# Cross-attention and NVFP4 feed-forward: half of each key tile through an fp32 copy, LN2 on VectorE, new orders

## The chip, the cores and the metric

The kernel runs on one core of a Trainium2 chip. The metric is device time in microseconds, from launch to the last write, as the median of three runs. Five engines work from queues of their own and meet at semaphores: TensorE (PE; its weight loads are shown as PEld), VectorE (DVE), ScalarE (ACT), GpSimd (POOL) and SyncE (SP), which issues the loads, key transposes and stores.

## What is computed

One decoder layer on x, 8 batches of 128 rows and 256 columns, all in fp32 precision: cross-attention with 16 heads of 128 over a context of 128 rows, then a gated feed-forward net whose weights are 4-bit codes with block scales.

```python
def reference(x, ctx, Wq, Wk, Wv, Wo, gq, gk, gate, gate_s, up, up_s, down, down_s):
    h = layernorm(x)
    q = rmsnorm(heads(h @ Wq)) * gq           # 16 heads of 128
    k = rmsnorm(heads(ctx @ Wk)) * gk
    v = heads(ctx @ Wv)
    p = softmax(q @ k.T / sqrt(128))
    x = x + concat(p @ v) @ Wo
    h = layernorm(x)
    Wg, Wu, Wd = (dequant_nvfp4(c, s) for c, s in ((gate, gate_s), (up, up_s), (down, down_s)))
    return x + (gelu_tanh(h @ Wg.T) * (h @ Wu.T)) @ Wd.T    # 2048 hidden
```

## The kernel before

fp32 precision is had from fp16: every operand is split into a high fp16 half and a low one, the rounding error, and `three` makes each product of three fp16 matmuls (high x high, low x high, high x low). ScalarE makes most high halves, VectorE most low ones (a `scalar_tensor_tensor` that subtracts the high half from the source), GpSimd a few.

Attention works on 32 tiles t (`NS`): batch t // 4, four of the 16 heads (`NG` = `HG` = 4), 128 rows. For a tile, `project_keys` fills the key bank in PSUM (one bank from tile 3 on), ScalarE squares it (`square_keys`, L584), VectorE sums the squares (`sum_keys`, L861), GpSimd takes the power -1/2 (`key_root`, L409), and VectorE scales the bank by it. Tiles 0 to 5 are scaled in fp32 (L808) and transposed by TensorE. From tile 6 on (`DMA_KEYS`) VectorE writes the scaled keys' high half in one instruction of 512 columns (`keys_natural_high`, L815) and the low half in four of 128 (`keys_natural_low`, L823); then a DMA transpose, issued by SP, brings both to `k_ring`. `project_keys` of the next tile waits for `k_normed`, which the last L823 raises. The queries go the same way with a sum of squares on TensorE (`sum_queries`), `query_root` (L414) and `square_low` (L405) on GpSimd. After the scores come `row_tops` (L831), `negate_tops`, `exponentials` (L571), `row_sums` (L842), `normalise_weights` (L398, GpSimd), `turn_weights`, the split of the turned weights (`weights_high`, `weights_low` L846), `mix`, `mix_low` (L870) and `project_out`.

At the end of a batch VectorE adds the attention to x (`add_attention`) and takes mean and variance (`ln2_moments`, `ln2_aggregate`, `ln2_variance`); GpSimd takes the root (`ln2_root`, L419) and normalises the 128 x 256 tile (`ln2_norm_tile`, L425); TensorE transposes it.

The feed-forward weights come in 8 chunks. VectorE turns a chunk's codes into fp16 numbers (`copy_codes`, two pairs of `mask_codes` L916 and L919, two `join_codes` L925, all uint16), ScalarE and VectorE split its scales, and GpSimd multiplies (`weights`, L443) six pieces: three for the high half of the scales, three for the low one. Chunks 0 and 1 are done during attention, each piece in two halves of 256 columns; the others in the tail. `gates_and_ups(u)` and `downs(u)` are the 32 feed-forward tiles; tiles 2 and 3 need chunk 1.

The order on every engine is written out by hand: a list of calls for slots 0 to 8, then a loop over slots s = 9 (`LEAD`) to `LAST`, in which each call takes a tile at a fixed distance from s, then the tail.

Of the kernel before, what the change touches and what calls it, by code (L numbers as in the profile page):

```python
# [58 lines left out]
def xattn_ffn(nc, x, ctx, ctx_t, wq, wk, wv_t, wo, gq, gk, packed, scales, out):  # L59
    with ExitStack() as stack:  # L60
# [54 lines left out]
        kn = sb("kn", [P, 2, 512], F32)  # L115
        prob = sb("prob", [P, 2, 512], F32)
# [47 lines left out]
        eps_set, kn_hi = sem("eps_set"), sem("kn_hi")  # L164
# [38 lines left out]
        LAST = NS + 7  # L203
# [19 lines left out]
        def k_nat(t):  # L223
            return kn[:, t % 2, :].bitcast(F16).rearrange("p (w n) -> p w n", w=2)

# [42 lines left out]

        def chunk_at(s):

            return {7: 0, 19: 1, 30: 2}.get(s)

        def slot_weights(s):

            for c, base in ((0, 12), (1, 24)):
                if base <= s < base + 12:
                    return c, (s - base) // 2, (s - base) % 2
            return None
# [13 lines left out]
        def _(sp):  # L292
# [29 lines left out]

            load_wk(0)
            load_ct(0, 2)
            load_wk(1)
            load_wq(0)
            load_wk(2)
            load_wq(1)
            load_wk(3)
            load_x()  # L330
            load_wq(2)
            load_wo(0)
            load_wv()
            load_wq(3)
            load_wo(1)
            load_cx(2, B)
            load_ct(2, B)
            load_cx(0, 2)
# [30 lines left out]
        def _(pool):  # L369
# [41 lines left out]

            def query_root(t):
# [8 lines left out]

            def ln2_norm_tile(b):
                pool.wait_ge(ln2_rstd, b + 1)
                need(pool, ln2_turned, b)
                nc.gpsimd.tensor_scalar(xn2[:, :], x_sb[:, b, :], ln2_small[:, 0:1], ln2_small[:, 3:4],  # L425
                                        ALU.subtract, ALU.mult).then_inc(ln2_norm, 1)
# [80 lines left out]
            for s in range(LEAD, LAST):  # L507
# [8 lines left out]
                if valid(s):  # L516
                    normalise_weights(s)
# [992 lines left out]
```

## Time and profile before

| | us |
|---|---|
| median of three runs (343.43 to 343.53) | 343.45 |
| the profiled execution | 342.67 |
| its span on the core | 340.9 |
| TensorE busy | 316.7 (93%) |
| VectorE busy | 273.9 (80%) |
| ScalarE busy | 214.6 (63%) |
| GpSimd busy | 221.6 (65%) |

The rows that follow further down are from this execution, in microseconds from the start of its span. Busy time of TensorE is modelled to the end of a matmul's drain; where one instruction's work follows another's, the second starts before the first one's recorded end, so the cost of an instruction in a full queue is read from start to start.

### The profile page before, as it was taken

What the parts mean: (1) busy time and instruction counts of PE and PEld (TensorE: products, weight loads), DVE (VectorE), ACT (ScalarE), POOL (GpSimd) and SP (SyncE); (2) the same over time, 40 slices, a digit from 0 to 9 for tenths busy, and PEclk for the clock granted to TensorE, in tenths of its full rate; (3) what the DMA queues carried; (4) which work ended last, traced back from release to release, by engine and by line L of the source; (5) the groups of instructions that cost most, each with busy time, mean ns of one, the idle gap of its engine ahead of it and who ended that gap; (6) DMA issues with size and microseconds to landing.
All of it is one profiled execution on the core that took longest, in us unless ns stands there. A gap on an engine that the chain in (4) does not pass through costs nothing.

```text
span 340.9 us, 8264 instructions
## 1 busy us (share of the span) xinstructions
PE 316.7 (93%) x2972; PEld 228.0 (67%) x2972; DVE 273.9 (80%) x622; ACT 214.6 (63%) x533; POOL 221.6 (65%) x227
## 2 busy tenths in 40 slices
PE   1698998999999999899999999999999999999995
PEld 0476776787778787678786866655566555666554
DVE  3999999999999999999999966794458557833353
ACT  3979898887879787788797895332333333233321
POOL 2599889698679799698998896577026806560000
PEclk9999999999999999999999999999999999999999
DMA  7997122333424232315151300000000000000011
GB/s 213 393 375 308 71 56 57 67 75 59 83 46 99 53 88 54 89 33 109 34 110 35 63 0 2 0 2 0 2 1 3 0 0 2 0 2 0 0 63 62
DMA packets 37415, 23.07 MB, mean 68 GB/s; under 512 B 29184, under 2 KB 34432, under 8 KB 37120
## 3 DMA queue, kind: packets, MB, share of 16 engines
q1 hardware_dynamic: 36816, 22.29, 24.3%
q8 instruction: 24, 0.39, 0.5%
q10 hardware_dynamic: 560, 0.26, 0.3%
q14 instruction: 15, 0.12, 0.1%
HBM read 14.68 MB, written 1.05 MB: 46 GB/s over the span
## 4 chain that ended last, share of the span: by engine, by line
PE 44%; DVE 40%; issue 8%; POOL 4%; DMA 1%; ACT 1%; DVEq 0%; POOLq 0%
PE bank L1180 14%; PE bank L1182 14%; PE bank L1181 14%; DVE kn L823 5%; DVE kn L815 4%; DVE kss L861 4%; DVE bank L831 4%; DVE pt_ring L846 4%; DVE q_ring L853 4%; DVE u_ring L870 3%; DMA x_sb<-x 1%; POOL k_rstd L409 1%; DVE stage L919 1%; DVE stage L925 1%; DVE kn L808 1%
## 5 line engine op out<-in xcount | busy, mean ns | idle before, releaser
L571 ACT ACTIVATE prob<-bank,neg_top,q_rstd 128x128 f32<-128x128 f32 x128 | 57.0, 468 | 3.8 <-DVE neg_top L836 3.7
L443 POOL TENSOR_TENSOR ffn<-stage,sc_hi 128x512 f16<-128x512 f16 (+1 forms) x30 | 32.2, 1088 | 37.9 <-DVE stage L925 37.9
L619 ACT ACTIVATE prob<-bank 128x512 f32<-128x512 f32 x32 | 19.1, 597 | 51.8 <-PE bank L1182 51.8
L947 DVE SCALAR_TENSOR_TENSOR bank<-bank,prob 128x512 f32<-128x512 f32 x32 | 22.3, 698 | 35.2 <-ACT prob L619 35.2
L1180 PE MATMUL bank<-xt_hi,ffn 128*128 128x512 f16 x128 | 48.5, 379 | 0.0
L1181 PE MATMUL bank<-xt_lo,ffn 128*128 128x512 f16 x128 | 48.5, 379 | 0.0
L1182 PE MATMUL bank<-xt_hi,ffn 128*128 128x512 f16 x128 | 48.5, 379 | 0.0
L409 POOL TENSOR_TENSOR k_rstd<-kss,mhalf 128x4 f32<-128x4 f32 x32 | 32.6, 1020 | 23.0 <-DVE kss L861 22.5
L1180 PE MATMUL bank<-xt_hi,wq_hi 128*128 128x128 f16 x256 | 44.5, 219 | 2.1 <-DVE xt_lo L787 1.8
L1182 PE MATMUL bank<-xt_hi,wq_lo 128*128 128x128 f16 x256 | 44.5, 219 | 0.0
L1181 PE MATMUL bank<-xt_lo,wq_hi 128*128 128x128 f16 x256 | 44.5, 219 | 0.0
L1180 PE MATMUL bank<-m_hi,u_ring 128*128 128x256 f16 x128 | 34.9, 273 | 1.6 <-DVE x_sb L881 1.6
L630 ACT ACTIVATE pt_ring<-bank 128x512 f16<-128x512 f32 x32 | 19.1, 597 | 26.3 <-DVE bank L947 23.9
L1180 PE MATMUL bank<-ffn,pt_ring 128*128 128x256 f16 x128 | 34.9, 273 | 0.2 <-DVE pt_ring L953 0.2
L405 POOL TENSOR_TENSOR q_sq_lo<-q_sq 128x512 f16<-128x512 f32 x32 | 33.8, 1055 | 1.9 <-ACT q_sq L598 1.9
L1182 PE MATMUL bank<-ffn,pt_ring 128*128 128x256 f16 x128 | 34.9, 273 | 0.0
L1181 PE MATMUL bank<-ffn,pt_ring 128*128 128x256 f16 x128 | 34.9, 273 | 0.0
L1181 PE MATMUL bank<-m_lo,u_ring 128*128 128x256 f16 x128 | 34.9, 273 | 0.0
L1182 PE MATMUL bank<-m_hi,u_ring 128*128 128x256 f16 x128 | 34.9, 273 | 0.0
L398 POOL TENSOR_TENSOR pn<-prob,rden 128x512 f32<-128x512 f32 x32 | 33.9, 1060 | 0.8 <-DVE rden L842 0.8
L414 POOL TENSOR_TENSOR q_rstd<-qms,mhalf 128x4 f32<-128x4 f32 x32 | 32.7, 1022 | 2.1 <-DVE qms L876 2.1
L953 DVE TENSOR_TENSOR pt_ring<-bank,pt_ring 128x512 f16<-128x512 f32 x32 | 22.1, 689 | 12.8 <-ACT pt_ring L630 12.7
(116 smaller groups left out, 981.4 us busy)
## 6 DMA issues: line engine op xcount, KB each, us to landing
stage<-packed SPq DMA_DIRECT2D x1, 3072.0 KB, 10.2
stage<-scales SPq DMA_DIRECT2D x64, 48.0 KB, 2.1
stage<-wq SPq DMA_DIRECT2D x4, 512.0 KB, 8.6
stage<-wo SPq DMA_DIRECT2D x2, 1024.0 KB, 12.2
stage<-wk SPq DMA_DIRECT2D x4, 256.0 KB, 5.9
stage<-wv_t SPq DMA_DIRECT2D x1, 1024.0 KB, 12.8
out<-x_sb SPq DMA_DIRECT2D x8, 128.0 KB, 1.8
x_sb<-x SPq DMA_DIRECT2D x1, 768.0 KB, 9.9
```

Source lines behind the costliest of these rows:

```text
L398: nc.gpsimd.tensor_tensor(heads(pn[:, t % 2, :]), heads(prob[:, t % 2, :]), rden[:, t % 4, :].unsqueeze(2).broadcast_to([P, HG, T]), ALU.m ...
L405: nc.gpsimd.tensor_tensor(q_sq_lo[:, :], q_sq[:, :], q_sq_hi, ALU.subtract).then_inc(q_sq_split, 1)
L409: nc.gpsimd.tensor_tensor(k_rstd[:, t % 4, :], kss[:, t % 4, :], mhalf[:, 0:HG], ALU.pow).then_inc(k_rstd_done, 1)
L414: nc.gpsimd.tensor_tensor(q_rstd[:, t % 4, :], qms[:, t % 4, :], mhalf[:, 0:HG], ALU.pow).then_inc(q_rstd_done, 1)
L443: ins = nc.gpsimd.tensor_tensor(dst[:, :, k], mags[:, :, k], sc[:, k].unsqueeze(1).broadcast_to([P, 2, b - a]), ALU.mult)
L571: ins = nc.scalar.activation(prob[:, t % 2, h], S_BANK[t % 2][:, h], ACT.Exp, scale=q_rstd[:, t % 4, i:i + 1], bias=neg_top[:, t % 4, i:i ...
L619: nc.scalar.activation(prob[:, u % 2, :], bank[GATE[u % 2]][:, :], ACT.Gelu_apprx_tanh, scale=1.0 / (S_F * S_X)).then_inc(gelued, 1)
L947: nc.vector.scalar_tensor_tensor(out=up[:, :], in0=up[:, :], scalar=S_I / (S_F * S_X), in1=prob[:, u % 2, :], op0=ALU.mult, op1=ALU.mult). ...
L953: nc.vector.tensor_tensor(pt_ring[:, u % 2, 1, :], bank[UP[u % 2]][:, :], pt_ring[:, u % 2, 0, :], ALU.subtract).then_inc(h_lo, 1)
L1180: nc.tensor.matmul(dst, a_hi, b_hi, start=first, stop=False)
L1181: nc.tensor.matmul(dst, a_hi, b_lo, start=False, stop=False)
L1182: return nc.tensor.matmul(dst, a_lo, b_hi, start=False, stop=last)
```

## The change

From tile 6 on, the high half of two heads is written as before, and the other two heads are written scaled in fp32 to a new tile `kn_part`, in two instructions of 256 columns. VectorE subtracts for two heads only. For the other two, ScalarE copies `kn_part` to the high half (`keys_part_high`) and GpSimd subtracts it for the low half (`keys_part_low`); the DMA transpose waits for `k_part_lo` too. `ln2_norm_tile` moves from GpSimd to VectorE. The products of chunks 0 and 1 stand in other slots, chunk 1's mostly two to a slot from slot 33 on, and its decode starts four slots later, chunk 2's three. The load order, the lists of slots 0 to 8 and the loops are drawn anew; TensorE's loop now does a tile's scores, mix and output projection one or two slots earlier relative to the queries.

```diff
+        kn_part = sb("kn_part", [P, 2, 256], F32)
-        LAST = NS + 7
+        LAST = NS + 10
+        def k_full(t):
+            return kn_part[:, t % 2, :]
+        CHUNK_SLOT = (6, 23, 33)
+        PIECE_SLOT = ((11, 12, 14, 15, 17, 18, 20, 21, 23, 24, 26, 27), (29, 30, 31, 31, 32, 32, 33, 33, 34, 34, 35, 35))
         def chunk_at(s):
-            return {7: 0, 19: 1, 30: 2}.get(s)
+            return CHUNK_SLOT.index(s) if s in CHUNK_SLOT else None
-        def slot_weights(s):
...
+        def pieces_at(s):
+            return [(c, n // 2, n % 2) for c, at in enumerate(PIECE_SLOT) for n, x in enumerate(at) if x == s]
@@ SP
+            load_ct(0, 2)
             load_wk(0)
-            load_ct(0, 2)
             load_wk(1)
...
             def turn_keys(t):
                 sp.wait_ge(k_normed, t + 1)
+                sp.wait_ge(k_part_lo, t + 1 - DMA_KEYS)
                 sp.wait_ge(scores, t - NK + 1)
@@ GpSimd
+            def keys_part_low(t):
+                pool.wait_ge(k_part_hi, t + 1 - DMA_KEYS)
+                nc.gpsimd.tensor_tensor(k_nat(t)[:, 1, 256:512], k_full(t), k_nat(t)[:, 0, 256:512],
+                                        ALU.subtract).then_inc(k_part_lo, 1)
             for s in range(LEAD, LAST):
+                if valid(s + 2):
+                    keys_part_low(s + 2)
+                if valid(s - 1):
+                    normalise_weights(s - 1)
+                if valid(s + 3):
+                    key_root(s + 3)
...
@@ ScalarE
+            def keys_part_high(t):
+                act.wait_ge(kn_hi, t + 1 - DMA_KEYS)
+                nc.scalar.activation(k_nat(t)[:, 0, 256:512], k_full(t), ACT.Copy).then_inc(k_part_hi, 1)
...
+                if valid(s + 3):
+                    keys_part_high(s + 3)
@@ VectorE
             def keys_natural_high(t):
                 dve.wait_ge(k_rstd_done, t + 1)
                 wait_turned(dve, t - 2)
-                nc.vector.tensor_tensor(heads(k_nat(t)[:, 0, :]), heads(k_bank(t)[:, :]),
-                                        k_rstd[:, t % 4, :].unsqueeze(2).broadcast_to([P, HG, D]),
-                                        ALU.mult).then_inc(kn_hi, 1)
+                need(dve, k_part_lo, t - DMA_KEYS - 1)
+                for out_v, h in ((heads(k_nat(t)[:, 0, :])[:, 0:2, :], slice(0, 2)),
+                                 (k_full(t).rearrange("p (h n) -> p h n", h=2), slice(2, 4))):
+                    ins = nc.vector.tensor_tensor(out_v, heads(k_bank(t)[:, :])[:, h, :],
+                                                  k_rstd[:, t % 4, h].unsqueeze(2).broadcast_to([P, 2, D]), ALU.mult)
+                ins.then_inc(kn_hi, 1)
             def keys_natural_low(t):
                 dve.wait_ge(kn_hi, t + 1 - DMA_KEYS)
-                for i in range(HG):
+                for i in range(2):
...
+            def ln2_norm_tile(b):
+                dve.wait_ge(ln2_rstd, b + 1)
+                need(dve, ln2_turned, b)
+                nc.vector.tensor_scalar(xn2[:, :], x_sb[:, b, :], ln2_small[:, 0:1], ln2_small[:, 3:4],
+                                        ALU.subtract, ALU.mult).then_inc(ln2_norm, 1)
```

VectorE, one slot of the loop before: from the key sum (`kss`) to the next queries' low half (`q_ring`); `kn` is the keys' scaling and low half, `pt_ring` the weights, `u_ring` the mix, `bank7` the row tops. A decode step stands at its end.

```order
L861 TENSOR_REDUCE kss<-k_sq 128x4
L870 SCALAR_TENSOR_TENSOR u_ring<-bank3,u_ring 128x512
L846 SCALAR_TENSOR_TENSOR pt_ring<-bank2,pt_ring 128x512
L876 TENSOR_SCALAR qms<-bank7 128x4
L815 TENSOR_TENSOR kn<-bank4,k_rstd 128x512
L842 RECIPROCAL rden<-den 128x4
L823 SCALAR_TENSOR_TENSOR kn<-bank4,k_rstd,kn 128x128 x4
L916 TENSOR_SCALAR sign16<-code16 128x768
L919 TENSOR_SCALAR stage<-code16 128x768
L831 TENSOR_REDUCE bank7<-bank0 128x4
L853 SCALAR_TENSOR_TENSOR q_ring<-bank5,gains,q_ring 128x512
```

VectorE, the same part of a slot now, one with an LN2 normalisation (`xn2`) and the copy of chunk 1's codes.

```order
L878 TENSOR_REDUCE kss<-k_sq 128x4
L918 TENSOR_SCALAR xn2<-x_sb,ln2_small 128x256
L863 SCALAR_TENSOR_TENSOR pt_ring<-bank2,pt_ring 128x512
L893 TENSOR_SCALAR qms<-bank7 128x4
L887 SCALAR_TENSOR_TENSOR u_ring<-bank3,u_ring 128x512
L933 COPY code16<-stage 128x768
L832 TENSOR_TENSOR kn<-bank4,k_rstd 128x256
L832 TENSOR_TENSOR kn_part<-bank4,k_rstd 128x256
L859 RECIPROCAL rden<-den 128x4
L840 SCALAR_TENSOR_TENSOR kn<-bank4,k_rstd,kn 128x128 x2
L848 TENSOR_REDUCE bank7<-bank0 128x4
```

The scaling is split in two, two of four subtractions are gone, and the normalisation stands right behind the key sum.

GpSimd, one slot of the loop before: `ffn` is a weight product, `q_rstd` and `k_rstd` are the roots, `pn` the normalised weights.

```order
L443 TENSOR_TENSOR ffn<-stage,sc_hi 128x2x128
L414 TENSOR_TENSOR q_rstd<-qms,mhalf 128x4
L405 TENSOR_TENSOR q_sq_lo<-q_sq 128x512
L398 TENSOR_TENSOR pn<-prob,rden 128x512
L409 TENSOR_TENSOR k_rstd<-kss,mhalf 128x4
```

GpSimd, one slot and the start of the next now.

```order
L419 TENSOR_TENSOR kn<-kn_part,kn 128x256
L403 TENSOR_TENSOR pn<-prob,rden 128x512
L414 TENSOR_TENSOR k_rstd<-kss,mhalf 128x4
L424 TENSOR_TENSOR q_rstd<-qms,mhalf 128x4
L447 TENSOR_TENSOR ffn<-stage,sc_hi 128x2x128
L410 TENSOR_TENSOR q_sq_lo<-q_sq 128x512
L419 TENSOR_TENSOR kn<-kn_part,kn 128x256
```

The new subtraction heads the slot, ahead of the weights and the key root.

GpSimd at the end of attention before: the roots of the last two LN2 (`ln2_small`) with their normalisations (`xn2`), and the last products of chunk 1.

```order
L398 TENSOR_TENSOR pn<-prob,rden 128x512
L443 TENSOR_TENSOR ffn<-stage,sc_lo 128x2x128
L419 TENSOR_TENSOR ln2_small<-ln2_small,mhalf 128x1
L425 TENSOR_SCALAR xn2<-x_sb,ln2_small 128x256
L443 TENSOR_TENSOR ffn<-stage,sc_lo 128x2x128 x5
L419 TENSOR_TENSOR ln2_small<-ln2_small,mhalf 128x1
```

GpSimd at the same place now.

```order
L403 TENSOR_TENSOR pn<-prob,rden 128x512
L447 TENSOR_TENSOR ffn<-stage,sc_hi 128x2x128
L429 TENSOR_TENSOR ln2_small<-ln2_small,mhalf 128x1
L447 TENSOR_TENSOR ffn<-stage,sc_hi 128x2x128 x4
L447 TENSOR_TENSOR ffn<-stage,sc_lo 128x2x128 x6
L429 TENSOR_TENSOR ln2_small<-ln2_small,mhalf 128x1
```

Ten products of chunk 1 follow the last but one LN2 root in a row, where there were five and a normalisation.

## Rows read from the trace of the kernel before

**Rows 1.** Busy time by stretch: us and instructions per engine, granted clock, DMA share.

```profile
core 0: us, PE busy (x) PEld busy (x) DVE busy (x) ACT busy (x) POOL busy (x), PEclk, DMA share, GB/s
10.00:50.00 40.00, 34.48 (x372) 26.89 (x371) 39.23 (x88) 35.82 (x88) 33.39 (x31) 1.00 0.66 240
50.00:195.00 145.00, 137.83 (x1679) 111.84 (x1677) 143.86 (x375) 119.94 (x339) 123.34 (x130) 1.00 0.33 68
```

**Rows 2.** Waits: who waited for whom, us in total, times, longest.

```profile
PEld bank L1180 <- DVE kn L823: 9.0, 20, 1.1
```

**Rows 3.** Timeline, VectorE: start, us, line, op, out and in, idle before.

```profile
93.11 0.68 DVE L815 TENSOR_TENSOR kn<-bank,k_rstd 128x512 f16<-128x512 f32 x1
...
103.92 0.68 DVE L815 TENSOR_TENSOR kn<-bank,k_rstd 128x512 f16<-128x512 f32 x1
104.51 0.17 DVE L842 RECIPROCAL rden<-den 128x4 f32<-128x4 f32 x1
104.63 1.13 DVE L823 SCALAR_TENSOR_TENSOR kn<-bank,k_rstd,kn 128x128 f16<-128x128 f32 x4
...
108.51 0.41 DVE L901 SCALAR_TENSOR_TENSOR xt_lo<-bank,xt_hi 128x256 f16<-128x256 f32 x1
...
109.51 0.68 DVE L815 TENSOR_TENSOR kn<-bank,k_rstd 128x512 f16<-128x512 f32 x1
...
190.30 0.68 DVE L815 TENSOR_TENSOR kn<-bank,k_rstd 128x512 f16<-128x512 f32 x1
```

**Rows 4.** Timeline, all engines, one slot: the key loop and two output projections.

```profile
101.22 0.27 PE L1180 MATMUL bank<-m_hi,u_ring 128*128 128x256 f16 x1
...
105.82 0.39 PE L1180 MATMUL bank<-wk_hi,ct_hi 128*128 128x512 f16 x1
...
106.48 0.39 PE L1217 MATMUL bank<-ident,xn 128*128 128x128 f32 x2
...
106.68 0.60 ACT L584 ACTIVATE k_sq<-bank 128x512 f32<-128x512 f32 x1 [0.49 <-PE bank L1182]
106.70 0.27 PE L1180 MATMUL bank<-m_hi,u_ring 128*128 128x256 f16 x1
...
107.31 0.69 DVE L861 TENSOR_REDUCE kss<-k_sq 128x4 f32<-128x516 f32 x1 [0.22 <-ACT k_sq L584]
...
111.41 0.39 PE L1180 MATMUL bank<-wk_hi,ct_hi 128*128 128x512 f16 x1
```

**Rows 5.** Groups by line and shape: count, busy us, mean ns, idle before.

```profile
L443 POOL TENSOR_TENSOR ffn<-stage,sc_lo 128x256 f16<-128x256 f16 x12 | 8.2, 697 | 0.0
...
L419 POOL TENSOR_TENSOR ln_small<-ln_small,mhalf 128x1 f32<-128x1 f32 x8 | 4.7, 583 | 8.9 <-DVE ln_small L895 8.9
...
L781 DVE TENSOR_SCALAR ffn<-x_sb,mean_var,rstd 128x256 f32<-128x256 f32 x2 | 0.7, 410 | 0.6 <-POOL rstd L383 0.6
...
L539 ACT ACTIVATE cx_hi<-ffn 128x256 f16<-128x256 f32 x1 | 0.5, 452 | 0.0
```

**Rows 6.** Timeline, GpSimd: a root, then a subtraction of 512 columns.

```profile
196.81 1.03 POOL L414 TENSOR_TENSOR q_rstd<-qms,mhalf 128x4 f32<-128x4 f32 x1
197.82 1.04 POOL L405 TENSOR_TENSOR q_sq_lo<-q_sq 128x512 f16<-128x512 f32 x1
```

**Rows 7.** Timeline: VectorE instructions on SBUF beside GpSimd ones.

```profile
19.36 2.13 POOL L393 TENSOR_TENSOR wq_lo<-stage,wq_hi 128x1024 f16<-128x1024 f32 x1
19.88 1.63 DVE L777 TENSOR_SCALAR var_eps<-mean_var 128x2 f32<-128x2 f32 x1
...
140.32 1.19 DVE L919 TENSOR_SCALAR stage<-code 128x768 uint16<-128x768 uint16 x1
...
152.49 1.02 POOL L414 TENSOR_TENSOR q_rstd<-qms,mhalf 128x4 f32<-128x4 f32 x1
152.81 0.35 DVE L919 TENSOR_SCALAR stage<-code 128x768 uint16<-128x768 uint16 x1
```

**Rows 8.** Timeline, end of attention: last products of chunk 1, third gate tile.

```profile
210.67 3.54 POOL L443 TENSOR_TENSOR ffn<-stage,sc_lo 128x256 f16<-128x256 f16 x5
...
216.12 0.10 PEld L1180 LDWEIGHTS bank<-xt_hi,ffn 128*128 128x128 f16 x1
```

More of the change, by code:

```diff
@@ L635, in _ @@
             square_keys(0)
-            split("wq0")
             split("wk2")
@@ L966, in _ @@
             ln_means(0)
+            ln_variances(0)
             split("wk0")
-            ln_variances(0)
             gain()
-            split("wk1")
             ln_norm_tile(0)
             ln_norm_tile(1)
+            split("wk1")
             sum_keys(0)
-            split("wq0")
+            split("wk2")
             ln_low(0)
-            split("wk2")
             sum_keys(1)
             normalise_keys(0)
+            split("wq0")
+            normalise_keys(1)
+            sum_keys(2)
@@ L994, in _ @@
-            ln_means(2)
-            negate_tops(0)
+            keys_low(1)
+            ln_means(1)
+            normalise_keys(3)
+            row_tops(0)
+            ln_variances(1)
+            queries_low(1)
+            ln_moments(2)
+            negate_tops(0)
+            sum_keys(4)
+            keys_low(2)
+            m_low(0)
+            row_tops(1)
+            query_means(1)
+            normalise_keys(4)
+            split("wq3")
+            ln_means(2)
+            negate_tops(1)
@@ L996, in _ @@
+            row_sums(0)
+            queries_low(2)
+            m_low(1)
+            m_low(2)
+            query_means(2)
             ln_moments(3)
+            keys_low(3)
+            split("cx_a")
+            row_sums(1)
             ln_variances(2)
-            m_low(0)
-            split("wq3")
-            query_means(1)
-            normalise_keys(3)
-            m_low(1)
-            row_tops(1)
-            row_sums(0)
-            keys_low(2)
-            ln_means(3)
-            negate_tops(1)
@@ L1037, in _ @@
+            m_low(5)
+            ln_means(3)
+            m_low(6)
+            ln_variances(3)
+            keys_natural_high(6)
             query_means(4)
-            keys_natural_high(6)
             ln_low(2)
             keys_natural_low(6)
+            weights_low(1)
+            m_low(7)
+            queries_low(5)
+            row_tops(4)
+            sum_keys(7)
+            ln_low(3)
+            negate_tops(4)
+            keys_low(5)
             row_sums(3)
+            query_means(5)
@@ L1066, in _ @@
-            keys_natural_low(8)
+            mix_low(2)
+            row_sums(5)
+            row_tops(6)
             queries_low(7)
-            mix_low(2)
-            row_tops(6)
+            negate_tops(6)
             sum_keys(9)
-            negate_tops(6)
+            weights_low(4)
+            query_means(7)
             ln_low(5)
-            row_sums(5)
-            split("cx_b")
+            mix_low(3)
             keys_natural_high(9)
-            weights_low(4)
+            row_sums(6)
@@ L1122, in _ @@
                     query_means(s + 1)
+                if valid(s - 3):
+                    mix_low(s - 3)
+                if batch_end(s - 4):
+                    add_attention((s - 4) // NG)
+                if batch_end(s - 5):
+                    ln2_aggregate((s - 5) // NG)
+                if chunk_at(s + 2) is not None:
+                    copy_codes(chunk_at(s + 2))
                 if valid(s + 3):
```

464 lines of the change are left out of this document (215 added, 249 removed).

## The prediction

> **What bounds the kernel now.** I read busy time by stretch first, then the waits, then one slot of each engine in the timeline. TensorE's granted clock is 1.00 (2.4 GHz) throughout. VectorE is the full engine in attention: busy 143.86 of the 145 us from 50 to 195 and 39.23 of the 40 from 10 to 50, while TensorE stands for 7.2 and 5.5 us of these [rows 1] (somewhat more, since a short wait hides behind the drain of the last matmul). After some 215 us the feed-forward tiles keep TensorE full, so only what comes before can shrink. The wait that recurs is a key projection on VectorE's last key subtraction, L823: 9.0 us in 20 waits [rows 2]. It is a loop: the single key bank is free for the next tile only after square (ScalarE), sum (VectorE), root (GpSimd), scaling L815 and four subtractions L823.
>
> A slot is one tile of 128 rows and four heads. From the scaling of tile 14 (93.11) to that of tile 31 (190.30), 17 slots take 97.2 us, 5.72 each [rows 3]. TensorE's own work is read from a slot without a stall: from one output projection (101.22) to the next (106.70) are 5.48, with an LN2 transpose of 0.22 (106.48 to 106.70) [rows 4]; so 5.26, and 5.32 on average with a transpose in one of four. The gap of 0.40 a slot is VectorE's: 17 x 0.40 = 6.8 us.
>
> **The key split.** Before, VectorE spends 0.59 on the scaling (103.92 to 104.51) and 1.05 on four subtractions (busy 1.13; starts follow 0.08 closer than ends): 1.64 us [rows 3]. After, it writes two halves of 256 columns and subtracts two heads. A VectorE instruction of 256 columns that reads PSUM is busy 0.41 (108.51) [rows 3], 0.33 start to start; two are 0.66, and two subtractions half of 1.05, 0.52: 1.18 us. That saves 0.46 us on each of 26 tiles (6 to 31), 12.0 us. Bounds: if each half cost a whole scaling, 2 x 0.59 + 0.52 = 1.70, nothing is saved; the row of 256 columns says otherwise and I take 0.46.
>
> ScalarE gets a 256-column copy; the nearest row is 0.45 [rows 5]. Its busy time, 119.94 of 145 [rows 1], is 4.7 in a slot of 5.72, so it stays near 5.1, under 5.32. In its order the copy stands last in a slot, and the next slot's weight copy and key square queue behind it. GpSimd gets a subtraction of 256 columns, between a product of that size, 0.70 [rows 5], and a subtraction of 512, 1.04 [rows 6]; I take 0.65 start to start, its own size's. GpSimd's slot has four instructions of 1.0 (196.81 to 197.82) [rows 6]; with the subtraction, two products in three slots (12 in 17) and an LN2 root of 0.6 [rows 5] in one of four it is 4.0 + 0.65 + 0.46 + 0.15 = 5.26 us. That fits under 5.32, barely; the LN2 normalisation that leaves GpSimd is what makes room. The key transposes also wait for this subtraction now, and SP's scale loads queue behind them; the score that needs a transpose comes more than two slots later, over 10 us, so I cost it at nothing.
>
> **LN2 on VectorE.** The nearest row is the same form, L781, two in 0.7 us [rows 5], 0.35 each; six of eight fall before the tail: 2.1 us. The other bound is a VectorE instruction on SBUF alone that stood until a streaming GpSimd subtraction ended: L777, 1.63 us beside L393 [rows 7]. The new order puts the step just behind the key sum, where GpSimd starts the key root of four columns. Such a root did not hold VectorE up: L919 took 0.35 beside L414 [rows 7], so I take 0.35. The Trainium skill, SBUF — State Buffer, "SBUF: two separate sides", says that a VectorE instruction in a two-port mode and a GpSimd one take a shared port pair by an exclusive lock for a whole instruction. L777 beside L393 agrees, L919 beside L414 doesn't; by the rule each LN2 step could wait for a GpSimd instruction, which is a rival below.
>
> **What is late next.** VectorE is relieved by 12.0 - 2.1 = 9.9 us over slots 6 to 31, more than TensorE can use; so TensorE becomes the bound, if the loop closes. Before, it runs from projection to projection, 105.82 to 111.41, 5.59 us [rows 4]. After: projection to square 0.86, to the sum 0.63 [rows 4], sum 0.60, then weights, means and mix subtractions of 1.27 (which cover the root of 1.0), then 0.66 for the halves, 0.11 for the reciprocal, 0.52, and a release of 0.1: 4.75 us. That is 0.5 under 5.26; LN2 steps of 0.35 fit in it. What doesn't fit are chunk 1's decode steps: two pairs of masks at up to 1.19 each [rows 7], 2.4 a pair. VectorE's own slot without them was 5.59 (103.92 to 109.51), with 0.22 idle at 107.31 and an LN2 step of 0.33 [rows 3, 4]; 5.04 less 0.46 is 4.58, so 0.7 of 5.26 is idle and takes some of a pair, and the loop's slack 0.5: 1.2 stay of each, and 0.2 for the code copy, 2.6 us. Slots 15 to 31 give **6.8 - 2.6 = 4.2 us**.
>
> From 44 to 93 us VectorE is full as well and tiles 6 to 13 save 8 x 0.46 = 3.7; one more mask pair of chunk 0 now stands ahead, at 0.7 (two at 0.35) to 2.4. I take **2.5 us**. Before 44 us no work leaves VectorE. The redrawn order turns more keys before the first queries; what it can win is the 1.63 us wait of L777 [rows 7] and little else, and a late piece in the new order of loads could cost as much: **1.0 us**, bounds -2 and +3. Tail: ten quarter products of chunk 1 now follow the last attention weights in a row, at 0.71 each (five in 3.54) some 7 us. They ended at 214.2 before, 1.9 ahead of the third gate tile at 216.12 [rows 8]; two gate tiles and four output projections cover them again: **0**, bounds -2 and +1.
>
> **Sum.** 4.2 + 2.5 + 1.0 = 7.7; 340.9 - 7.7 = 333.2 us of span. The profiled run took 342.67, 1.77 more than its span, and the median of the runs, 343.45, is 0.78 above it; I keep both: 333.2 + 1.77 + 0.78 = **335.7 us**.
>
> **Rivals.** *Nothing lost*: the decode steps are absorbed and the early stretches give their full saving, 6.8 + 3.7 + 2 = 12.5: 331.0 us. For it: VectorE gets 0.7 of idle time a slot. Against: three engines are then above 90%. *GpSimd becomes the bound*: if its subtraction costs 1.04, the 512-column row, its slot is 5.26 + 0.39 = 5.65; slots 15 to 31 win 17 x 0.07 = 1.2, with 1.9 from the rest 3.1: 340.3 us. For it: the step heads GpSimd's slot and waits for ScalarE's last copy. Against: the 256-column product, 0.70. *The port lock*: each LN2 step waits for a GpSimd instruction, 1.0, of which 0.2 is covered by the slack that is left: six x 0.8 = 4.8; 7.7 - 4.8 = 2.9: 340.5 us. L777 speaks for it, L919 against. *Slower*: the key root stands on GpSimd behind weights and a subtraction that waits for a copy at the end of ScalarE's slot, and the loop closes late. It decides from the point where GpSimd's slot passes 5.72 + (2.5 + 1.0) / 17 = 5.93, that is 0.7 of waiting on top of 5.26; at 1.0 of waiting a slot is 6.26, 17 x 0.54 - 3.5 = 5.7 is lost: 349.1 us. Against: by the rows a copy lands about when GpSimd's query subtraction ends. *The change doesn't relieve VectorE*: halves cost wholes, and LN2's 2.1 eats the early gain: within 0.2% of 343.45.
>
> **How the numbers follow.** Chances: forecast (332.5 to 338) 0.58, nothing lost 0.10, GpSimd 0.11, lock 0.07, no relief 0.05, slower 0.09. Faster: 0.58 + 0.10 + 0.11 + 0.07 = 0.86 by more than 0.2% (0.7 us), about what a measurement of this kernel can tell from no change. The range goes from 331.0, over the bounds of the early stretches, to the GpSimd and lock cases: 341.5.
>
> **What would show it.** Right: halves at 0.66 a pair and two subtractions at 0.52; slots 15 to 31 at 5.4 to 5.5; VectorE's busy share in them near nine tenths; hardly a wait of a key projection on the subtractions; TensorE idle mostly around chunk 1's masks. Wrong: key roots that start late behind GpSimd's subtraction, LN2 normalisations above 1 us, a third gate tile that waits for products, or a first score later than before.

## The result, and the profile after

The changed kernel takes 339.76 us (338.84 to 340.29), the kernel before beside it 343.44: a ratio of 0.989, 95% interval 0.987 to 0.991. It is 3.7 us faster, where 7.7 were forecast: the time lies in the range, the gain is just under half. The profiled execution took 338.84 us with a span of 336.9, 4.0 less than before.

The prediction's marks, the scalings of single tiles in VectorE's timeline, now written as two halves (L832), of tiles 6, 14, 17, 23, 28 and 31:

```profile
43.98 0.41 DVE L832 TENSOR_TENSOR kn<-bank,k_rstd 128x256 f16<-128x256 f32 x1
...
91.27 0.42 DVE L832 TENSOR_TENSOR kn<-bank,k_rstd 128x256 f16<-128x256 f32 x1
...
107.37 0.42 DVE L832 TENSOR_TENSOR kn<-bank,k_rstd 128x256 f16<-128x256 f32 x1
107.71 0.41 DVE L832 TENSOR_TENSOR kn_part<-bank,k_rstd 128x256 f32<-128x256 f32 x1
108.04 0.17 DVE L859 RECIPROCAL rden<-den 128x4 f32<-128x4 f32 x1
108.16 0.61 DVE L840 SCALAR_TENSOR_TENSOR kn<-bank,k_rstd,kn 128x128 f16<-128x128 f32 x2
108.69 0.69 DVE L848 TENSOR_REDUCE bank<-bank 128x4 f32<-128x512 f32 x1
...
139.19 0.39 DVE L832 TENSOR_TENSOR kn<-bank,k_rstd 128x256 f16<-128x256 f32 x1
...
169.47 0.41 DVE L832 TENSOR_TENSOR kn<-bank,k_rstd 128x256 f16<-128x256 f32 x1
...
185.06 0.39 DVE L832 TENSOR_TENSOR kn<-bank,k_rstd 128x256 f16<-128x256 f32 x1
```

The three of these marks that [rows 3] do not show, tiles 6, 23 and 28 in the kernel before:

```profile
44.27 0.69 DVE L815 TENSOR_TENSOR kn<-bank,k_rstd 128x512 f16<-128x512 f32 x1
...
144.95 0.68 DVE L815 TENSOR_TENSOR kn<-bank,k_rstd 128x512 f16<-128x512 f32 x1
...
173.09 0.68 DVE L815 TENSOR_TENSOR kn<-bank,k_rstd 128x512 f16<-128x512 f32 x1
```

| stretch | before, us | after, us | won | predicted |
|---|---|---|---|---|
| start to tile 6 | 44.27 | 43.98 | 0.3 | 1.0 |
| tiles 6 to 14 | 48.84 | 47.29 | 1.6 | 2.5 |
| start to tile 14 together | 93.11 | 91.27 | 1.8 | 3.5 |
| tiles 14 to 23 | 51.84 | 47.92 | 3.9 | |
| tiles 23 to 28 | 28.14 | 30.28 | -2.1 | |
| tiles 28 to 31 | 17.21 | 15.59 | 1.6 | |
| tiles 14 to 31 together | 97.19 | 93.79 | 3.4 | 4.2 |
| tile 31 to the end of the span | 150.6 | 151.8 | -1.2 | 0 |

The slot of tiles 14 to 23 is 5.32 us, exactly the work of TensorE that the prediction read from [rows 4]: there the change does all it can. Around chunk 1's decoding, tiles 23 to 28, it is 6.06, slower than before. The kernel before decodes chunk 1 earlier, with its first pair of masks at 139.43 and 140.32, so the 3.9 won up to tile 23 and the 2.1 lost up to 28 hold in part the same steps in another place. The same in busy time by stretch, the changed kernel:

```profile
core 0: us, PE busy (x) PEld busy (x) DVE busy (x) ACT busy (x) POOL busy (x), PEclk, DMA share, GB/s
50.00:195.00 145.00, 141.66 (x1737) 116.63 (x1736) 140.57 (x365) 130.19 (x381) 134.54 (x150) 1.00 0.41 70
95.00:145.00 50.00, 49.91 (x637) 41.85 (x635) 47.62 (x128) 45.79 (x137) 48.79 (x56) 1.00 0.43 77
```

Beside [rows 1]: VectorE has fallen from 143.86 to 140.57 of 145, less than to the nine tenths that the prediction named as a mark, GpSimd risen from 123.34 to 134.54; from 95 to 145 us TensorE and GpSimd are both full (49.91 and 48.79 of 50). The waits of a key projection on the last subtraction (total, times, longest) are fewer, 7.5 us in 13 where [rows 2] had 9.0 in 20, but not gone, as another of its marks had it; 4.6 of the 7.5 lie behind 139 us, at the decoding:

```profile
PEld bank L1205 <- DVE kn L840: 7.5, 13, 1.2
```

### The profile page after: what moved, and what is told of

Read it like the earlier page. It is cut to its first block, busy times and chain, and to the rows that moved or that the text cites. A ratio compares the mean times of both kernels' runs of the same rounds, so it can differ in the third digit from the quotient of the medians.

```text
span 336.9 us, 8291 instructions
## 1 busy us (share of the span) xinstructions
PE 315.6 (94%) x2972; PEld 227.8 (68%) x2972; DVE 269.7 (80%) x604; ACT 220.8 (66%) x559; POOL 229.1 (68%) x245
## 3 DMA queue, kind: packets, MB, share of 16 engines
q1 hardware_dynamic: 36816, 22.29, 27.8%
## 4 chain that ended last, share of the span: by engine, by line
PE 66%; DVE 21%; issue 5%; POOL 4%; ACT 1%; DMA 1%; DVEq 0%; SPq 0%; ACTq 0%; POOLq 0%
PE bank L1205 21%; PE bank L1207 20%; PE bank L1206 20%; DVE kss L878 3%; PE bank L1253 3%; DVE q_ring L870 2%; DVE u_ring L887 2%; DVE pt_ring L863 2%; POOL k_rstd L414 1%; DMA stage<-wk 1%; DVE bank L848 1%; DVE kn L832 1%; DVE kn_part L832 1%; DVE kn L840 1%; POOL q_sq_lo L410 1%
## 5 line engine op out<-in xcount | busy, mean ns | idle before, releaser
L414 POOL TENSOR_TENSOR k_rstd<-kss,mhalf 128x4 f32<-128x4 f32 x32 | 33.9, 1060 | 15.3 <-DVE kss L878 15.1
L403 POOL TENSOR_TENSOR pn<-prob,rden 128x512 f32<-128x512 f32 x32 | 34.5, 1079 | 1.5 <-DVE rden L859 1.5
L410 POOL TENSOR_TENSOR q_sq_lo<-q_sq 128x512 f16<-128x512 f32 x32 | 34.7, 1085 | 0.7
L424 POOL TENSOR_TENSOR q_rstd<-qms,mhalf 128x4 f32<-128x4 f32 x32 | 32.3, 1010 | 2.6 <-DVE qms L893 2.6
```

Source lines behind the costliest of these rows:

```text
L403: nc.gpsimd.tensor_tensor(heads(pn[:, t % 2, :]), heads(prob[:, t % 2, :]), rden[:, t % 4, :].unsqueeze(2).broadcast_to([P, HG, T]), ALU.m ...
L410: nc.gpsimd.tensor_tensor(q_sq_lo[:, :], q_sq[:, :], q_sq_hi, ALU.subtract).then_inc(q_sq_split, 1)
L414: nc.gpsimd.tensor_tensor(k_rstd[:, t % 4, :], kss[:, t % 4, :], mhalf[:, 0:HG], ALU.pow).then_inc(k_rstd_done, 1)
L424: nc.gpsimd.tensor_tensor(q_rstd[:, t % 4, :], qms[:, t % 4, :], mhalf[:, 0:HG], ALU.pow).then_inc(q_rstd_done, 1)
```

## The experiments

All variants at a glance: ratio to the kernel before with its interval, then the marks in each one's profile. A `moved` kernel is the changed kernel with an order edited; all_again repeats all_moved, ln2_moved and squares_first add to it; `before_` kernels start from the kernel before. The marks are those of one execution each; after_again and scales_moved, whose orders agree up to tile 14, differ there by 1.4 us.

| kernel | median, us | ratio | tile 14 at | 14 to 31 | 31 to end |
|---|---|---|---|---|---|
| after_again | 339.33 | 0.990 (0.987 to 0.992) | 91.19 | 93.81 | 151.8 |
| masks_moved | 336.76 | 0.981 (0.979 to 0.983) | 90.63 | 91.70 | 152.3 |
| scales_moved | 339.20 | 0.988 (0.986 to 0.990) | 92.56 | 94.01 | 151.2 |
| start_moved | 337.62 | 0.984 (0.982 to 0.986) | 89.72 | 93.82 | 151.8 |
| all_moved | 336.07 | 0.979 (0.977 to 0.981) | 90.00 | 91.91 | 151.7 |
| all_again | 334.89 | 0.977 (0.975 to 0.979) | 89.40 | 91.87 | 151.7 |
| ln2_moved | 336.16 | 0.979 (0.977 to 0.981) | 89.52 | 92.07 | 152.2 |
| squares_first | 337.11 | 0.983 (0.981 to 0.985) | 90.94 | 91.87 | 151.7 |
| no_split | 342.67 | 0.997 (0.995 to 0.998) | 94.39 | 95.68 | 150.8 |
| ln2_pool | 343.09 | 1.000 (0.998 to 1.001) | 91.89 | 96.93 | 151.8 |
| ln2_pool_early | 343.13 | 1.000 (0.999 to 1.001) | 93.08 | 97.11 | 151.9 |
| before_split | 344.65 | 1.003 (1.002 to 1.004) | 92.69 | 98.46 | 151.5 |
| before_both | 340.96 | 0.993 (0.991 to 0.995) | 93.09 | 94.49 | 151.9 |
| before_masks | 344.89 | 1.004 (1.003 to 1.006) | 94.75 | 98.06 | 150.4 |
| old_loads | 351.12 | 1.023 (1.022 to 1.025) | 103.57 | 93.78 | 151.8 |

### Chunk 1's masks and joins

The changed kernel as the measure, and one in which the decode steps of the loop stand elsewhere in the slot.

> The changed kernel itself once more, as the measure for the three variants beside it: 339.8 us, 339.0 to 340.3, ratio to the kernel before 0.989. A profile of it should show the same places: chunk 1's masks on VectorE (L939, L942) at 0.6 to 1.2 us each, its joins (L948) at 0.7 to 1.3, the scale split of chunk 2 (L953) at 1.8, and TensorE 3.5 us idle between 138 and 180.

> The masks and joins of chunks 0 to 2 in the loop move from just ahead of the key sum, where GpSimd runs the subtraction of 256 columns and the attention weights, to just ahead of the key scaling, where it runs the four-column query root. Theory A (a VectorE step on SBUF alone is held until the streaming GpSimd instruction beside it ends, and that is what chunk 1 costs): masks at 0.35 each, joins at 0.55, the four steps of chunk 1 take 2.3 us of VectorE instead of 5.2, TensorE's 3.5 us of idle time between 138 and 180 falls to 1.0 to 1.5, the time to 337.3 to 337.8. Theory B (the steps cost by their number and place in the key loop, not by what GpSimd does): durations stay at 0.6 to 1.2 or the loop loses as much behind the key scaling: 339.3 to 340.2.

```diff
-                if chunk_at(s - 1) is not None:
-                    join_codes(chunk_at(s - 1), 0)
...
-                if chunk_at(s - 2) is not None:
-                    mask_codes(chunk_at(s - 2), 1)
...
                 if valid(s + 3):
                     sum_keys(s + 3)
...
+                if chunk_at(s - 1) is not None:
+                    join_codes(chunk_at(s - 1), 0)
...
+                if chunk_at(s - 2) is not None:
+                    mask_codes(chunk_at(s - 2), 1)
...
                 if valid(s + 3):
                     keys_natural_high(s + 3)
```

VectorE and GpSimd in the changed kernel, timeline, masks L939 and L942 and join L948 with the attention weights L403 beside them:

```profile
153.03 0.73 DVE L939 TENSOR_SCALAR sign<-code 128x768 uint16<-128x768 uint16 x1
153.50 1.16 POOL L403 TENSOR_TENSOR pn<-prob,rden 128x512 f32<-128x512 f32 x1
153.68 1.19 DVE L942 TENSOR_SCALAR stage<-code 128x768 uint16<-128x768 uint16 x1
...
159.75 1.04 POOL L403 TENSOR_TENSOR pn<-prob,rden 128x512 f32<-128x512 f32 x1
159.94 1.27 DVE L948 TENSOR_TENSOR stage<-stage,sign 128x768 uint16<-128x768 uint16 x1
```

The same steps in masks_moved, beside the query root L424:

```profile
154.87 1.11 POOL L424 TENSOR_TENSOR q_rstd<-qms,mhalf 128x4 f32<-128x4 f32 x1
155.33 0.35 DVE L939 TENSOR_SCALAR sign<-code 128x768 uint16<-128x768 uint16 x1
155.60 0.35 DVE L942 TENSOR_SCALAR stage<-code 128x768 uint16<-128x768 uint16 x1
...
160.56 1.01 POOL L424 TENSOR_TENSOR q_rstd<-qms,mhalf 128x4 f32<-128x4 f32 x1
160.77 0.53 DVE L948 TENSOR_TENSOR stage<-stage,sign 128x768 uint16<-128x768 uint16 x1
```

The mask that takes 1.19 us ends 0.2 behind the weights beside which it stands; beside a root it takes 0.35. Tiles 23 to 28 go from 30.3 us to 28.3, the time from 339.33 to 336.76: theory A, a little beyond its numbers, and 2.6 of the 4.0 us that the forecast was too low. The edit moves the steps as well as shortening them. Busy time from tile 23 to 28, the changed kernel and then masks_moved, columns as above, tells the two apart:

```profile
139.19:169.47 30.28, 28.78 (x355) 23.43 (x351) 29.67 (x76) 26.78 (x77) 26.54 (x31) 1.00 0.41 62
138.56:166.88 28.32, 27.78 (x349) 22.82 (x346) 26.82 (x75) 25.95 (x76) 26.92 (x31) 1.00 0.34 67
```

VectorE had 0.6 us of idle time there, so a better place alone could give no more than that; its busy time fell by 2.85, and the stretch by 2.0.

### The scale split of chunk 1

> The three scale splits in the loop (L953) move from just ahead of the key sum to just ahead of the key scaling. Theory A (held by GpSimd's query subtraction and attention weights): the last one takes 0.95 us instead of 1.84, the turned weights of tile 28 are split 0.9 us earlier, TensorE's wait of 0.7 to 0.9 us for tile 29's transpose at 194 is gone, 0.5 to 0.9 us faster: 338.9 to 339.3. Theory B (the end of attention is bound by something else, the loss only moves to the next transpose or output projection): within 0.3 of the changed kernel, 339.5 to 340.1.

```diff
-                if chunk_at(s - 7) is not None:
-                    scales_low(chunk_at(s - 7))
                 if valid(s + 3):
                     sum_keys(s + 3)
...
+                if chunk_at(s - 7) is not None:
+                    scales_low(chunk_at(s - 7))
...
                 if valid(s + 3):
                     keys_natural_high(s + 3)
```

The split at 192 us is chunk 1's (its products follow on GpSimd from 196.83), not chunk 2's, as an expectation calls it. Changed kernel, end of attention, all engines: the split L953 of VectorE, the weights split L863 behind it, and the transpose of TensorE that needs the bank:

```profile
192.26 1.04 POOL L403 TENSOR_TENSOR pn<-prob,rden 128x512 f32<-128x512 f32 x1
192.27 1.84 DVE L953 SCALAR_TENSOR_TENSOR sc_lo<-stage,sc_hi 128x768 f16<-128x768 f32 x1
194.03 0.68 DVE L863 SCALAR_TENSOR_TENSOR pt_ring<-bank,pt_ring 128x512 f16<-128x512 f32 x1
...
194.86 0.63 PE L1253 MATMUL bank<-ident,pn 128*128 128x128 f32 x4 [0.73 <-DVE pt_ring L863]
```

And in scales_moved, VectorE's timeline:

```profile
195.65 0.95 DVE L953 SCALAR_TENSOR_TENSOR sc_lo<-stage,sc_hi 128x768 f16<-128x768 f32 x1
```

The split takes 0.95, TensorE no longer stands 0.73 before that transpose, and the stretch from tile 31 to the end is 0.6 shorter (151.2). The time doesn't show it: 0.988 and 0.990 have overlapping intervals, and this execution's tile 14 came 1.4 us late, from the start that the edit doesn't touch. The mechanism is seen, its gain in time is not resolved.

### Two steps of the start

> Two VectorE steps of the start change place: the split of the later contexts (ct_b, L807, 1.88 us beside GpSimd's attention weights) moves from ahead of the negated tops of tile 2 to behind the fifth product split, where GpSimd runs roots, and the LN1 variance of the last two batches (L791, 0.89 us beside the attention weights) goes ahead of the product split it stood behind. Theory A (VectorE bounds the start and is held there by GpSimd): 0.95 and 0.16 us, VectorE gets 1.6 us, and TensorE has done 1.0 to 1.6 us more by 60 us: 338.2 to 338.8. Theory C (the start is bound by GpSimd, whose late square splits the query sums wait for): 0.3 to 0.7 us, since only the square split beside the context split gets shorter: 339.1 to 339.5.

```diff
             queries_low(3)
-            split("ct_b")
             negate_tops(2)
...
             m_low(4)
+            split("ct_b")
             normalise_keys(5)
...
             ln_means(3)
-            m_low(6)
             ln_variances(3)
+            m_low(6)
```

Changed kernel: the context split L807 of VectorE between the weights L403 and the square split L410 of GpSimd. By the durations it waits for the first (to 35.07), then the second waits for it:

```profile
34.01 1.88 DVE L807 SCALAR_TENSOR_TENSOR ct_lo<-ffn,ct_hi 128x768 f16<-128x768 f32 x1
...
34.04 1.03 POOL L403 TENSOR_TENSOR pn<-prob,rden 128x512 f32<-128x512 f32 x1
35.03 1.75 POOL L410 TENSOR_TENSOR q_sq_lo<-q_sq 128x512 f16<-128x512 f32 x1
```

The same split in start_moved, beside roots:

```profile
36.84 0.94 DVE L807 SCALAR_TENSOR_TENSOR ct_lo<-ffn,ct_hi 128x768 f16<-128x768 f32 x1
```

Tile 14 comes at 89.72 instead of 91.19, 1.5 us earlier, and nothing else differs (93.82 and 151.8). A start differs that much between executions too (scales_moved), so the medians decide: 337.62 us, 1.7 faster, with intervals that don't overlap (0.984 and 0.990). Theory A, again by more than its numbers.

### The three together, and the LN2 step too

> The three moves at once: masks and joins, scale splits, and the two steps of the start. If they act in different stretches and add up: 2.6 + 0.5 + 1.8 us below the changed kernel's 339.5, 334.4 to 335.4 us. If one engine stands behind the one relieved (GpSimd, 5.2 us of a 5.3 us slot): 336 or more.

> The kernel with the three moves once more, as the measure for the run beside it: 335.1 to 336.6, median 336.1.

336.07 us, and 334.89 in a second set. By the marks the three add up: the stretches of all_again are those of start_moved and masks_moved (89.40 and 91.87), and at the end 151.7, the 0.6 of scales_moved less than the 152.3 of masks_moved. By the times, 334.4 to 335.4 were expected if they add up and 336 or more if not: the second set says the one, the first the other. The marks behind tile 14, which leave the start's variation out, speak for the first. Both beat the changed kernel and the one before (0.977 to 0.979).

> The kernel with the three moves, and in it the LN2 normalisation too, from behind the key sum (0.40 to 0.83 us, held by the attention weights) to just ahead of the key scaling beside the query root (0.40 expected). If hold on VectorE always costs: 0.4 x 4 = 1.6 us less than with the three moves, 334.0 to 335.0. If VectorE has idle time in these slots (0.3 a slot between 110 and 150), nothing: 335.2 to 336.5.

```diff
                 if valid(s + 3):
                     sum_keys(s + 3)
-                if batch_end(s - 6):
-                    ln2_norm_tile((s - 6) // NG)
...
+                if batch_end(s - 6):
+                    ln2_norm_tile((s - 6) // NG)
...
                 if valid(s + 3):
                     keys_natural_high(s + 3)
```

336.16 us: nothing won. But the edit shortens little: four of the six normalisations take 0.40 us where three did in all_again, one went from 0.41 to 0.82, and together they fall from 3.6 to 3.0, not by 1.6. Tiles 14 to 31 take 92.07 instead of 91.9. What the hold costs here is read better from the changed kernel: from 95 to 145 us three held normalisations (0.52, 0.82 and 0.82) stand in a stretch in which TensorE is busy 49.91 of 50, so they cost nothing there.

### Which part of the change brings the gain

> The changed kernel without the key split: VectorE scales four heads in one instruction and subtracts four, ScalarE's copy and GpSimd's subtraction are gone; all else as in the changed kernel. The prediction's step (VectorE gets 0.46 us a tile, TensorE can use most of it): VectorE was idle 0.3 us in a slot of 5.32 between 110 and 150, so 0.15 a slot there and the whole 0.46 a slot where VectorE is full, 17 x 0.15 + 8 x 0.46 + 1 us more around chunk 1's masks: 346 to 347 us, slower than the kernel before. Rival (the gain came from the new orders, the split only moves work about): 339 to 341.

```diff
-                for out_v, h in ((heads(k_nat(t)[:, 0, :])[:, 0:2, :], slice(0, 2)),
...
+                nc.vector.tensor_tensor(heads(k_nat(t)[:, 0, :]), heads(k_bank(t)[:, :]),
...
-                for i in range(2):
+                for i in range(HG):
...
-                if valid(s + 2):
-                    keys_part_low(s + 2)
...
-                if valid(s + 3):
-                    keys_part_high(s + 3)
```

342.67, 3.3 us slower than after_again by the medians (2.4 by the ratios), between the two expectations. The key loop binds again, as the waits of no_split show:

```profile
PEld bank L1186 <- DVE kn L821: 13.9, 23, 1.2
```

The loss is 1.9 us from tile 14 to 31 where 2.6 and 1.0 at the masks were expected. That the loop's slack of 0.5 us takes most of 0.46 a tile fits this; no run shows it by itself.

> The changed kernel with the LN2 normalisation back on GpSimd, behind the key root of the slot (1.22 us each), all else as changed. Prediction's step (it makes the room that GpSimd needs; on VectorE it costs six times 0.35 of idle time): GpSimd's slot grows by 0.3 on average to 5.4 to 5.5 and binds, 1 to 2.5 us slower than the changed kernel, 340.5 to 342. Rival (the step on VectorE is held by the attention weights, 0.4 to 0.8 us each, and that costs time): 337.5 to 339. Neither: 339 to 340.3.

> Again the changed kernel with the LN2 normalisation on GpSimd, now directly behind the LN2 root, three GpSimd instructions earlier than in the run where it stood behind the key root and TensorE's LN2 transposes waited 0.8 to 1.6 us each for it. If that loss of 3.5 us was the late place: 339.5 to 340.5. If it is GpSimd's room (1.22 us in one of four slots of 5.2 in 5.3): the weights and the key root behind it are late instead, 341.5 to 343.

```diff
@@ ln2_pool, GpSimd
                 if valid(s + 3):
                     key_root(s + 3)
+                if batch_end(s - 6):
+                    ln2_norm_tile((s - 6) // NG)
@@ ln2_pool_early, GpSimd
                 if batch_end(s - 5):
                     ln2_root((s - 5) // NG)
+                    ln2_norm_tile((s - 5) // NG)
@@ both, VectorE
-                if batch_end(s - 6):
-                    ln2_norm_tile((s - 6) // NG)
```

343.1 us in both, beyond what was expected for GpSimd's room (340.5 to 342, 341.5 to 343): the whole gain is gone, though the key split is there. GpSimd's busy time from 95 to 145 is 49.02 and 48.73 of 50, as in the changed kernel; 1.22 us more every fourth slot don't fit, and only who waits differs. In the waits of ln2_pool it is TensorE's LN2 transpose:

```profile
PEld bank L1242 <- POOL xn L435: 6.5, 7, 1.6
```

In ln2_pool_early it is VectorE for key roots, and behind it the key projections:

```profile
PEld bank L1205 <- DVE kn L849: 12.6, 15, 1.9
...
DVE kn L841 <- POOL k_rstd L414: 7.7, 7, 1.9
```

> The kernel before with the key split alone: ScalarE's copy at the end of its slot, GpSimd's subtraction behind the key root, LN2 normalisation still on GpSimd, old orders, old places of the decode steps. If relief of VectorE is what pays: the prediction's 4.2 for slots 15 to 31 and 2.5 for 44 to 93, less what GpSimd's fuller slot (5.56 of 5.72) gives back: 338 to 340. If GpSimd must be relieved first or the new orders are what pays: 341.5 to 343.5.

> The kernel before with the key split and the LN2 normalisation on VectorE, both in the old orders: no new load order, no new lists, decode steps and products where they were. If the two belong together and the orders add little: 339 to 341. If the new orders carry what the two leave: 342 to 344. GpSimd's waits that showed with the split alone (VectorE on key roots 4.4 us, on query roots 4.2, TensorE on square splits 12.2) should fall by at least half in the first case.

```diff
@@ both, GpSimd and ScalarE
                     key_root(s + 4)
+                if valid(s + 3):
+                    keys_part_low(s + 3)
...
                     mix_high(s - 2)
+                if valid(s + 3):
+                    keys_part_high(s + 3)
@@ before_both, GpSimd
-                if batch_end(s - 5):
-                    ln2_norm_tile((s - 5) // NG)
@@ before_both, VectorE
                     sum_keys(s + 3)
+                if batch_end(s - 6):
+                    ln2_norm_tile((s - 6) // NG)
```

On VectorE the keys are written as in the change. The split alone makes the old kernel slower, 344.65 us, outside both expectations. VectorE is relieved as predicted, 47.09 of 50 us busy from 95 to 145, but GpSimd rises to 48.38, and all its customers wait, by the waits of before_split:

```profile
PEld bank L1350 <- POOL q_sq_lo L410: 7.2, 8, 1.2
...
DVE kn L848 <- POOL k_rstd L414: 4.4, 10, 0.6
DVE neg_top L869 <- POOL q_rstd L424: 4.2, 7, 1.4
```

The same waits in before_both, with LN2 on VectorE as well:

```profile
PEld bank L1349 <- POOL q_sq_lo L410: 1.6, 3, 0.8
...
DVE kn L838 <- POOL k_rstd L414: 1.3, 4, 0.6
DVE neg_top L859 <- POOL q_rstd L424: 0.4, 2, 0.2
```

340.96 us: 2.5 us faster than the kernel before in the old orders, where the split alone loses 1.1. LN2 on VectorE without the split was run in the new orders only: that is no_split, 0.997 of the kernel before. So neither brings the larger part of the gain without the other, and the new orders bring the rest, 1.2 to 1.6 us; the new orders with neither were not run.

### The masks in the old kernel, the loads, GpSimd's squares

> The kernel before with nothing changed but the place of the masks, joins and code copies: from behind the key subtractions to just ahead of the key scaling. Hold theory: the first pair of chunk 1 (0.97 and 1.19 us beside the attention weights at 140) falls to 0.35 to 0.95 and 0.35, and with it most of the 2.3 us in which TensorE is idle between 140 and 150: 341.5 to 342.8. If the steps cost by their place in the key loop: 343.3 or more.

The edit is that of masks_moved, made in the kernel before, with the code copies too. It is 1.5 us slower, on the side of the second expectation. The first pair of chunk 1's masks shrinks (0.76 and 0.35 us instead of 0.97 and 1.19), and its stretch, tiles 14 to 23, hardly (51.49 instead of 51.84). The loss stands elsewhere: 0.6 us from tile 6 to 14, 0.3 from 23 to 28, and 0.9 from 28 to 31, where chunk 2's code copy (0.96 at 191.93) now stands ahead of a scaling. In that kernel the loop of 5.59 us was the bound [rows 4], and steps ahead of the scaling lie on it, while behind the subtractions, where they stood, the next projection could cover them; this reading is argued, not shown by itself. What is shown is that the hold explains the duration of a step, not alone what the step costs.

> The changed kernel with the load order of the kernel before; all lists as changed. If the new load order carries part of the start: the third and fourth key weights and the first context values land after they are wanted (they were loaded behind the query weights), and the first score comes 1 us or more later than 20.7 to 21.0: 340.5 to 342. If the lists carry it, or nothing does: 339.0 to 340.3.

```diff
-            load_ct(0, 2)
             load_wk(0)
+            load_ct(0, 2)
             load_wk(1)
...
-            load_cx(0, 2)
...
+            load_cx(0, 2)
```

351.12 us, far outside both. ScalarE's list now splits the first context values early, and the old order loads them last; from the waits of old_loads:

```profile
ACT cx_hi L542 <- DMA ffn<-ctx: 11.3, 1, 11.3
```

TensorE's granted clock is 0.50 from 20 to 33 us in that profile, which may add to it. Loads and lists are one order; how much of the start the loads alone are worth can't be read from this.

> The kernel with the three moves, and on GpSimd two square splits of the start one place earlier: tile 0's ahead of the third key root, tile 3's ahead of the weights of tile 1. If TensorE's query sums bound the start: their waits (0.7 at 18 and 1.1 at 37 us) shrink and 0.5 to 1.5 us are won, 334.6 to 335.6. If VectorE, full from 20 to 50 us, bounds it: TensorE waits elsewhere, 335.6 to 336.6.

```diff
             low("wk3")
-            key_root(2)
             square_low(0)
+            key_root(2)
...
-            normalise_weights(1)
             square_low(3)
+            normalise_weights(1)
```

337.11 beside 334.89: 2.2 us slower, worse than either expectation. VectorE stands 2.0 us for the key root that was put back, and TensorE then for VectorE's query split; waits of squares_first, up to 60 us:

```profile
PEld bank L1205 <- DVE q_ring L870: 2.5, 3, 2.1
...
DVE kn L822 <- POOL k_rstd L414: 2.0, 1, 2.0
```

TensorE's waits for square splits do shrink, from 2.7 us in 3 to 1.8 in 2, and VectorE's loss outweighs it. As the edit also makes a key root late, and this profile had the clock at 0.50 from 19 to 22 us, it doesn't show by itself which of the two bounds the start.

## Why the prediction came out at twice the gain

**The key split** was priced right: two halves in 0.67 us (107.37 to 108.04; 0.66 predicted), two subtractions in 0.53 (0.52), and GpSimd's subtraction at 0.67 busy. The loop closes: tiles 14 to 23 at 5.32. The GpSimd rival fell with that price, and that its 340.3 us, like the 340.5 of the port lock rival, lies near the measured 339.8 is luck; but that its slot "fits barely" was the most important line of the working, and it was told as a side remark. The two runs with LN2 on GpSimd and the one with the split alone show that without that room all of the gain is lost.

**LN2 on VectorE** took longer than 0.35: 0.40 to 0.82, 3.7 us for the six. It cost nothing from 95 to 145 us, where TensorE is full all the same. The port lock rival had the right mechanism, and priced it in the one place where it doesn't matter.

**Chunk 1's decoding** is the first term that was mis-sized: 2.6 us were to stay, and 93.79 - 17 x 5.32 = 3.4 stayed. The sum counted the masks as held, at up to 1.19, 4.8 for the four (they took 3.7), and a code copy; the joins (1.27 and 0.71 us) were left out. The new order put all of them beside GpSimd's attention weights and the new subtraction ahead of these. The move of the masks and joins gave back 2.6 us of time, of which 2.1 in these slots; they then win 5.5, more than the forecast.

**Before tile 14** is the step that failed by most: 3.5 us were predicted, 1.8 came, short in both of its terms: 0.3 instead of 1.0 up to tile 6, 1.6 instead of 2.5 from there to tile 14. The redrawn start kept the wait on the LN1 variance that it was to win (1.62 us at 21.57, as L777 in [rows 7]) and put two more VectorE steps beside streaming GpSimd ones: 1.88 and 0.89 us, for 0.94 and 0.17 in start_moved. Both stand ahead of tile 6, and 1.5 us came back with their move. The row tops of the first score stand at 20.98 instead of 21.43, a difference that says little, since four profiles with this same start have them from 20.69 to 22.42. From tile 6 to 14 the second join of chunk 0 (1.35 us at 77.41) stood beside the attention weights; masks_moved won 0.5 us there, and what kept the rest stays open. The bound of -2 had named a late load as the risk, not this.

**The tail** was taken at nothing, with an eye on the third gate tile. That held: the products ended at 208.03. What was lost, 1.2 us, was lost earlier: 0.73 behind chunk 1's scale split, which took 1.84 beside the weights (1.30 in the kernel before), and 0.65 before the last output projection, for the split of its mix. Moving the scale split gave 0.6 of it back in the trace. The other part was not tried, and it is no hold: VectorE stood idle 0.93 us there for ScalarE's half of the mix.

So the key split worked as the prediction had it, and all four terms were too good. The larger part has one cause, which the moves show: VectorE steps on SBUF alone (the context split, the LN1 variance, the joins, the scale split) were left out of the sum, as if they cost no more than beside nothing or beside a root, while the new order set them beside a streaming instruction. Of the masks alone the sum had the held price. With the three moves the span is 332.9, 8.0 us won where 7.7 were forecast, in a kernel other than the one forecast. [Rows 7] had both durations; the order of both engines, read side by side, would have told which applies. The Trainium skill, SBUF — State Buffer, section "SBUF: two separate sides", says that a GpSimd instruction and a VectorE one in a two-port mode, or with two SBUF inputs beside a GpSimd one that reads SBUF, take a shared port pair by an exclusive lock, and that whichever starts first keeps it for the whole instruction. For streaming GpSimd instructions with two SBUF operands the masks, joins and splits shown above agree, in both directions; for the four-column roots that start first none does (two masks of 0.35 us, begun inside a root that ran from 154.87 to 155.98).

## What to carry to other kernels

Before a step is moved on VectorE, look which GpSimd instruction will stand beside it: here a mask of 768 columns took 0.35 us beside a four-column root and 1.19 beside the attention weights, while the 512-column subtractions that read PSUM (L863 and L887) took 0.67 to 0.69 in every slot. When work is taken off a full engine, price the engine that gets it first: here the same split came out 2.5 us ahead with 1.2 us cleared on GpSimd in one of four slots, and 1.1 behind without. And what a held step costs depends on the engine that binds there: nothing for the LN2 normalisations beside a full TensorE, 2.0 us for chunk 1's masks and first join in a stretch in which VectorE had 0.6 of idle time.

## What the hardware showed

The hold works in both directions, and there a four-column root is not exempt. In the changed kernel the third key root takes 1.92 us instead of 1.0, behind a VectorE split of 1024 columns that ran from 14.95 to 16.17; GpSimd's timeline:

```profile
15.11 1.92 POOL L414 TENSOR_TENSOR k_rstd<-kss,mhalf 128x4 f32<-128x4 f32 x1 [0.26 <-DVE kss L878]
```

Not every VectorE step on SBUF alone is held. The statistics of x for LN2 (L903) took 0.42 us at 93.17, inside GpSimd's subtraction L419 from 92.96 to 93.63, and 0.43 at 213.36, beside nothing.

TensorE's granted clock, 1.00 at the start of the changed kernel's profile, fell to 0.50 (1.2 GHz) for some 3 us in others, here no_split; ahead of it TensorE had been busy 2.08 of 3 us and 0.48 of 1. In the changed kernel's profile it was as busy at the same place, and the clock stayed. The row tops of no_split's first score stand 1.3 us later (22.29); 0.4 of it was there before the fall, and in the rest VectorE waits 0.82 for TensorE. In start_moved the clock was at 0.50 from 14 to 17 us, and its first score was not late (20.65). Busy time by stretch, columns as above, two of the changed kernel and then no_split:

```profile
14.60:17.60 3.00, 2.08 (x22) 1.26 (x19) 2.70 (x4) 2.56 (x7) 2.74 (x3) 1.00 1.03 412
17.60:18.60 1.00, 0.48 (x11) 0.40 (x12) 1.00 (x3) 1.00 (x2) 0.44 (x1) 1.00 1.06 387
...
15.00:18.00 3.00, 2.08 (x22) 1.26 (x19) 2.70 (x4) 2.57 (x7) 2.74 (x3) 1.00 1.04 407
18.00:19.00 1.00, 0.48 (x11) 0.40 (x12) 1.00 (x3) 1.00 (x2) 0.44 (x1) 1.00 1.04 378
19.00:20.00 1.00, 1.00 (x17) 1.00 (x16) 1.00 (x4) 1.00 (x2) 0.51 (x1) 0.81 1.07 393
20.00:21.00 1.00, 1.00 (x13) 1.00 (x11) 1.00 (x6) 0.47 (x1) 1.00 (x2) 0.50 1.08 405
...
23.00:24.00 1.00, 1.00 (x6) 0.69 (x5) 1.00 (x2) 0.79 (x2) 1.00 (x2) 0.98 1.09 369
```
